# One pipeline over all expert blocks, with zeros on TensorE during the last routing

## The diff under test

The two calls of `blocks` become one loop over all 23 blocks on TensorE, ScalarE and VectorE. The late table's steps on VectorE are cut by `yield` and run one at a time between the steps of the first blocks. VectorE makes the shared expert's first half (`gate_hidden`, `add_shared`) earlier in its order, and TensorE runs `down_step(0)` before the last `ranks`. The sync engine reads the table rows into registers before it waits for the scatters. Thirteen matmuls of a tile of zeros (128x128, into a bank that the next block overwrites) stand in TensorE's order, in groups of 3, 4, 2 and 4.

```diff
@@ -276,17 +276,28 @@
                 if p == 1:
                     clear(4)
 
-            for n in range(BLOCKS):
+            def find(n):
                 late = n >= EARLY
-                if n == 0 or n == EARLY:
-                    sp.wait_ge(table_ready, 1 + late)
-                    for done, batches in zip(scattered, (SEEN, B - SEEN)[:1 + late]):
-                        sp.wait_ge(done, 16 * batches * TOP_K)
+                row = n - EARLY * late
+                return sp.value_load(table[late][row:row + 1, 0:1]).with_bounds(min_val=0, max_val=CANDIDATES)
+
+            def gather(n, c):
                 if n >= IN_FLIGHT:
                     sp.wait_ge(y_out[n % IN_FLIGHT], 16 * (n // IN_FLIGHT))
-                row = n - EARLY * late
-                c = sp.value_load(table[late][row:row + 1, 0:1], min_val=0, max_val=CANDIDATES)
                 sp.dma_start(xg[n % IN_FLIGHT][:], xs[bass.ds(c * P, P), :]).then_inc(in_xg[n % IN_FLIGHT], 16)
+
+            sp.wait_ge(table_ready, 1)
+            found = [find(n) for n in range(EARLY)]
+            sp.wait_ge(scattered[0], 16 * SEEN * TOP_K)
+            for n in range(EARLY):
+                gather(n, found[n])
+            sp.wait_ge(table_ready, 2)
+            found += [find(n) for n in range(EARLY, IN_FLIGHT)]
+            sp.wait_ge(scattered[1], 16 * (B - SEEN) * TOP_K)
+            for n in range(EARLY, IN_FLIGHT):
+                gather(n, found[n])
+            for n in range(IN_FLIGHT, BLOCKS):
+                gather(n, find(n))
 
             for i in range(IN_FLIGHT):
                 sp.wait_ge(y_out[i], 16 * len(range(i, BLOCKS, IN_FLIGHT)))
@@ -545,6 +556,17 @@
                                        down_sb[:, cols], start=(c == 0), stop=(c == 1))
                 mm.then_inc(d_done, 1)
 
+            def block_expert(n):
+                late = n >= EARLY
+                row = n - EARLY * late
+                if n == EARLY:
+                    pe.wait_ge(table_ready, 2)
+                return pe.value_load(table[late][row:row + 1, 1:2]).with_bounds(min_val=0, max_val=E_ROUTED)
+
+            def stay_warm(times):
+                for _ in range(times):
+                    pe.matmul(s_bank[0][:, 0:P], warm[:], warm[:], start=True, stop=True)
+
             last = PAIRS - 1
             use = XT_USES + B - 1
             transposes(13, 1)
@@ -566,16 +588,17 @@
             out_project(B - 1, use + 1)
             logits(3)
             gate_up(0, 1)
+            pe.wait_ge(table_ready, 1)
+            experts = {n: block_expert(n) for n in range(2)}
+            pe.wait_ge(h_done, 1)
+            stay_warm(3)
             x2_transposes(LAST)
             pe.wait_ge(ez_ready, 4)
             ranks(3)
+            stay_warm(4)
             logits(LAST)
-
-
-            def block_expert(n):
-                late = n >= EARLY
-                row = n - EARLY * late
-                return pe.value_load(table[late][row:row + 1, 1:2], min_val=0, max_val=E_ROUTED)
+            stay_warm(2)
+
 
             def block_transpose(n):
 
@@ -619,40 +642,30 @@
                                    down_sb[:, bass.ds(e * I_FFN + c * P, P)], start=(c == 0), stop=(c == 1))
                 mm.then_inc(yb_done, 1)
 
-            def blocks(first, end):
-
-                experts = {first: block_expert(first)}
-                block_transpose(first)
-                block_transpose(first + 1)
-                block_gate_up(first, experts[first])
-                experts[first + 1] = block_expert(first + 1)
-                for n in range(first, end):
-                    if n + 2 < end:
-                        block_transpose(n + 2)
-                    if n + 1 < end:
-                        block_gate_up(n + 1, experts[n + 1])
-                    if n + 2 < end:
-                        experts[n + 2] = block_expert(n + 2)
-                    if n == BLOCKS - 1:
-                        pe.wait_ge(xglo_ready, BLOCKS)
-                        gate_up(1, 0)
-                    if n > first:
-                        block_down(n - 1, experts.pop(n - 1))
-                    elif not first:
-                        pe.wait_ge(in_down, 16)
-                        down_step(0)
-                    block_hidden_transpose(n)
-                    if n == BLOCKS - 1:
-                        pe.wait_ge(hid_ready, BLOCKS)
-                        gate_up(1, 1)
-                block_down(end - 1, experts[end - 1])
-
+            block_transpose(0)
+            block_transpose(1)
+            stay_warm(4)
+            pe.wait_ge(in_down, 16)
+            down_step(0)
             pe.wait_ge(ez_ready, LAST + 1)
             ranks(LAST)
-            pe.wait_ge(table_ready, 1)
-            blocks(0, EARLY)
-            pe.wait_ge(table_ready, 2)
-            blocks(EARLY, BLOCKS)
+            block_gate_up(0, experts[0])
+            for n in range(BLOCKS):
+                if n + 2 < BLOCKS:
+                    block_transpose(n + 2)
+                if n + 1 < BLOCKS:
+                    block_gate_up(n + 1, experts[n + 1])
+                else:
+                    pe.wait_ge(xglo_ready, BLOCKS)
+                    gate_up(1, 0)
+                if n + 2 < BLOCKS:
+                    experts[n + 2] = block_expert(n + 2)
+                if n:
+                    block_down(n - 1, experts.pop(n - 1))
+                block_hidden_transpose(n)
+            pe.wait_ge(hid_ready, BLOCKS)
+            gate_up(1, 1)
+            block_down(BLOCKS - 1, experts[BLOCKS - 1])
             pe.wait_ge(counts_read, 2)
             down_step(1)
 
@@ -818,24 +831,18 @@
                     act.wait_ge(y_out[n % IN_FLIGHT], 16 * (n // IN_FLIGHT))
                 act.activation(y_sb[n % IN_FLIGHT][:], y_bank[:, 0:P], ACT.Copy, scale=xg[n % IN_FLIGHT][:, P + 1:P + 2]).then_inc(y_ready, 1)
 
-            def blocks(first, end):
-
-                block_hi(first)
-                block_hi(first + 1)
-                block_silu(first)
-                for n in range(first, end):
-                    if n + 2 < end:
-                        block_hi(n + 2)
-                    if n + 1 < end:
-                        block_silu(n + 1)
-                    if n > first:
-                        block_y(n - 1)
-                    if n == BLOCKS - 1:
-                        silu(0)
-                block_y(end - 1)
-
-            blocks(0, EARLY)
-            blocks(EARLY, BLOCKS)
+            block_hi(0)
+            block_hi(1)
+            block_silu(0)
+            for n in range(BLOCKS):
+                if n + 2 < BLOCKS:
+                    block_hi(n + 2)
+                if n + 1 < BLOCKS:
+                    block_silu(n + 1)
+                if n:
+                    block_y(n - 1)
+            silu(0)
+            block_y(BLOCKS - 1)
             silu(1)
             for i in range(IN_FLIGHT):
                 act.wait_ge(y_out[i], 16 * len(range(i, BLOCKS, IN_FLIGHT)))
@@ -1018,6 +1025,7 @@
                     yield
                     dve.wait_ge(counts_read, 2)
                     dve.tensor_tensor(exists[:], exists[:], early[:], ALU.subtract).then_inc(table_step, 1)
+                    yield
                 else:
                     dve.scalar_tensor_tensor(full[:].rearrange(by_expert, e=E_ROUTED), count, 0.5 - P, edges.rearrange(by_expert, e=E_ROUTED),
                                              ALU.add, ALU.is_gt).then_inc(counts_read, 1)
@@ -1174,6 +1186,7 @@
             run(first_table, 1)
             copy_pt(15, 3)
             finish(norm)
+            gate_hidden(0)
             copy_o(15, 3)
             x2_lo(3)
             finish(first_table)
@@ -1187,9 +1200,7 @@
             finish(weight_steps(3))
             x2_lo(LAST)
             place(3)
-            gate_hidden(0)
-            finish(choose_steps(LAST))
-            finish(weight_steps(LAST))
+            gate_hidden(1)
 
             def block_lo(n):
                 dve.wait_ge(xghi_ready, n + 1)
@@ -1209,30 +1220,31 @@
                 dve.tensor_copy(hidT[n % 2][:].rearrange("p c t -> p (c t)"),
                                 hT_bank[:, 0:I_FFN]).then_inc(hidT_ready, 1)
 
-            def blocks(first, end):
-
-                block_lo(first)
-                block_lo(first + 1)
-                if not first:
-                    place(LAST)
-                    gate_hidden(1)
-                block_hidden(first)
-                for n in range(first, end):
-                    if n > first:
-                        block_hidT(n - 1)
-                    if n + 2 < end:
-                        block_lo(n + 2)
-                    if n + 1 < end:
-                        block_hidden(n + 1)
-                    if n == 0:
-                        add_shared(0)
-                        finish(table_steps(1))
-                    if n == BLOCKS - 1:
-                        hidden(0)
-                block_hidT(end - 1)
-
-            blocks(0, EARLY)
```

(26 more changed lines are left out.)

## The program it belongs to

```python
shared = (silu(x @ shared_gate.T) * (x @ shared_up.T)) @ shared_down.T
probs = sigmoid(x @ router_w.T + routing_bias)
scores, indices = top_k(probs, 2)              # 2 of 8 experts for each token
scores = scores / sum(scores)
g = silu(einsum('th,ehi->tei', x, gate_w))     # i = 256
u = einsum('th,ehi->tei', x, up_w)
combined = einsum('tei,eih,te->th', g * u, down_w, w)   # w: scores put at indices
out = x_before + tanh(g_ffn) * (shared + combined)
...
```

## Where the time went without the edit

| | |
|---|---|
| time, three runs | 206.56, 202.44, 203.22 us (median 203.22) |
| profiled execution, its own time | 202.16 us |
| its span in the trace | 200.4 us |
| TensorE matmul busy | 168.6 us (84%) |
| VectorE busy | 132.8 us (66%) |
| ScalarE busy | 107.5 us (54%) |
| GpSimd busy | 111.0 us (55%) |
| share of the chain that ended last | TensorE 61%, VectorE 13%, issue 8%, DMA 7% |

### Profiler output for the unedited kernel

The page is one execution under the profiler, slowest core; times in us unless marked ns, Lnnn a source line. Parts: engine busy times, 40 slices in busy tenths (PEclk is TensorE's granted clock), DMA queues, the critical chain, the costliest instruction groups (busy, mean ns, idle before and its releaser), DMA issues.

```text
span 200.4 us, 4721 instructions
## 1 busy us (share of the span) xinstructions
PE 168.6 (84%) x1400; PEld 140.9 (70%) x1400; DVE 132.8 (66%) x609; ACT 107.5 (54%) x399; POOL 111.0 (55%) x146
## 2 busy tenths in 40 slices
PE   7898789799998999998999988728686999999510
PEld 7786569697888988797978776626564776778410
DVE  1576998648885868876877886685643666663325
ACT  3468789268677457872686853115143555554200
POOL 5069889826795447757068765643054265555300
PEclk9999999999999999999999999985999999999995
DMA  5899980800000000010000000121022112221063
GB/s 152 254 390 400 406 330 26 344 10 11 7 3 13 2 3 27 18 40 0 3 0 18 14 29 17 41 68 51 3 73 80 40 47 70 53 66 34 6 190 126
DMA packets 10984, 17.35 MB, mean 87 GB/s; under 512 B 1947, under 2 KB 6817, under 8 KB 10832
## 3 DMA queue, kind: packets, MB, share of 16 engines
q1 hardware_dynamic: 9072, 14.02, 20.7%
q0 software_dynamic: 1312, 2.25, 3.7%
q10 hardware_dynamic: 576, 0.79, 1.1%
HBM read 9.99 MB, written 7.51 MB: 87 GB/s over the span
## 4 chain that ended last, share of the span: by engine, by line
PE 61%; DVE 13%; issue 8%; DMA 7%; ACT 4%; POOL 4%; SPq 2%; POOLq 0%; DVEq 0%; ACTq 0%
PE misc L383 7%; PE pt L618 7%; PE o_bank L372 7%; PE s_even L347 5%; PE pt L357 4%; DMA wv_raw<-wvT 4%; PE proj_q L304 3%; DVE probs L900 2%; ACT probs L687 2%; PE pt L607 2%; PE proj_k L304 2%; DMA probs<-ys 2%; PE proj_q L306 2%; PE proj_q L305 2%; PE proj_k L306 2%
## 5 line engine op out<-in xcount | busy, mean ns | idle before, releaser
L687 ACT ACTIVATE probs<-probs,negmax 128x128 f32<-128x128 f32 x128 | 49.9, 392 | 9.3 <-DVE negmax L900 9.3
L1286 POOL TENSOR_TENSOR probs<-probs,rinv 128x512 f32<-128x512 f32 x32 | 33.2, 1047 | 27.0 <-DVE rinv L914 26.8
L1391 POOL DMA_INDIRECT ys<-probsT,xg x23 | 22.6, 983 | 27.4 <-ACT probsT L819 16.8
L687 ACT ACTIVATION_READ_ACCUMULATOR probs<-probs,negmax 128x1 f32 x128 | 24.2, 189 | 0.0
L347 PE MATMUL s_even<-kT,qT 64*128 64x128 f32 x128 | 18.3, 284 | 3.1 <-issue 3.1
L1316 POOL DMA_INDIRECT xs<-xrow,slot x16 | 16.3, 1018 | 8.3 <-DVE slot L1006 4.3
L900 DVE CUSTOM_DVE_ANT_0 probs<-s_even,mask 128x128 f32<-128x128 f32 x64 | 17.8, 278 | 4.5 <-issue 4.5
L618 PEld LDWEIGHTS pt<-down_sb,v 128*128 128x128 f32 x92 | 12.1, 190 | 11.3 <-issue 11.3
L618 PE MATMUL pt<-down_sb,v 128*128 x92 | 16.2, 298 | 3.7 <-DVE v L1209 2.3
L347 PEld LDWEIGHTS s_even<-kT,qT 64*128 64x128 f32 x128 | 15.4, 187 | 5.4 <-issue 4.7
L347 PE MATMUL s_odd<-kT,qT 64*128 64x128 f32 x128 | 18.5, 285 | 0.0
(11 more groups left out here) (268 smaller groups left out, 453.7 us busy)
## 6 DMA issues: line engine op xcount, KB each, us to landing
xs<-pad SPq DMA_DIRECT2D x5, 858.0 KB, 5.5
xg<-xs SPq DMA_DIRECT2D x23, 66.0 KB
down_sb<-down SPq DMA_DIRECT2D x1, 1152.0 KB, 8.0
gu_raw<-gu SPq DMA_DIRECT2D x3, 256.0 KB, 6.6
wk_raw<-wkT SPq DMA_DIRECT2D x2, 256.0 KB, 5.2
wq_raw<-wqT SPq DMA_DIRECT2D x2, 256.0 KB, 6.7
mask<-mask SPq DMA_DIRECT2D x8, 64.0 KB, 2.2
wv_raw<-wvT SPq DMA_DIRECT2D x2, 256.0 KB, 7.1
```

What stands on the lines that cost most here:

```text
L687: e = act.activation(probs[:, r, l, :], probs[:, r, l, :], ACT.Exp, bias=negmax[:, r, l:l + 1], scale=-1.0, accum_out=rowsum[:, r, l:l + 1])
L1286: pool.tensor_tensor(quad, quad, rinv[:, r, 4 * u:4 * u + 4].unsqueeze(2).to_broadcast([P, 4, P]), ALU.mult).then_inc(norm_done, 1)
L1391: pool.indirect_dma_start(out=ys, out_offset=bass.IndirectOffsetOnAxis(ap=xg[n % IN_FLIGHT][:, P:P + 1].bitcast(U32), axis=0), in_=y_sb[n ...
```

## Measured

Faster: a run takes 2.8% less time than it did.

The changed kernel takes 197.32 us (median of ten runs, 195.97 to 199.36), the kernel before 203.05 us (ten runs): the ratio is 0.9716, 95% interval 0.9679 to 0.9754. The change is faster by 5.7 us; 195.8 us was forecast. Executions that took over 1.5% longer than the fastest of their kernel are called slow: the ratios leave them out, the medians do not, and the trace of the kernel before with zeros added is of such a one.

A forecast was written before the change was run, and what follows sets the result against it. TensorE was taken to set the end, with gains only between 133 and 156 us: 4.7 to the first down product plus 3.6 for the drain, 8.3, less 0.7 and 0.3, net about 7 from 203.22, giving 195.8 us, range 193.0 to 199.4.

The forecast's parts named there:

- The late table stands ahead of the first block's hidden copy on VectorE: VectorE, first block: cutting the table and making the shared half earlier moves the first down product from 144.71 to about 140, 4.7 us.
- The zeros and the moved shared down product hold the clock: TensorE, last batch's routing: zeros and the shared down product moved into the wait should hold the clock for most of it.
- the half rate costs the shared down product about 1 us: TensorE, shared down product: 2.05 us, about 1 us more than at full rate; the first two blocks' gate and up products pay too.
- No drain: Pipeline after five blocks: 11.8 us from 144.71 to 156.49, where five periods are 8.2 us, so 3.6 us to win.
- the late table's rows, which come late: Block 5's gather: the last scatter comes only about 1 us earlier, so its rows may be some 0.7 us late.
- The shared hidden products ahead of an attention copy: Early order: the shared hidden products move ahead of an attention copy, costing perhaps 0.3 us.
- The stretch from the sixth block's down product on (156.49 us before) is shifted whole: Even stretch of expert blocks behind 156.49 us: it is shifted whole, so the net gain of about 7 us is all on the path.

## Review

### Why the prediction was right, and where it failed

The main cause of the gain is the new order of the first blocks. With the shared expert's first half made early and the late table cut into steps, the first block's down product starts 20.62 us, not 25.41 us, behind an unchanged attention product: 4.79 us, forecast as 4.7. With this order alone (and the sync engine's early table reads), without zeros, without the one loop, and with the table loads as they were, the kernel took 199.06 us, 0.979 of the kernel before (0.969 to 0.989): some 4 us. No run splits this order into its pieces. With the one loop and the zeros added to it the kernel took 195.29 us on the same chip, another 3.8 us; that the diff also drops instructions behind the table loads then cost about 2 us (195.29 with them kept, 197.32 for the changed kernel; on one chip 195.03 with TensorE's kept, 197.04 without). These about make up the 5.7 us.

Point by point, as the prediction put it:

- *The late table stands ahead of the first block's hidden copy on VectorE; with it cut into steps and the shared half earlier the first down product starts at about 140.* Right in size: it started at 140.98, in an execution that was already 1.06 us later in an unchanged stage ahead of it. But the cutting didn't take the table out of the way: its last step (140.34) still stands right ahead of that copy (140.42). It starts 6.1 us earlier, 17.21 for 23.30 us behind the unchanged attention product, because the shared expert's down product, for which VectorE waited first, runs 5.6 us earlier and is added behind the table's first step.
- *The zeros and the moved shared down product hold the clock; the half rate costs the shared down product about 1 us.* The clock was 1.00 where it had been 0.72 and 0.50. But the term was mis-sized. By the timelines the shared expert's down product took 2.23 us before (2.05 as the chain counts it) and 1.95 us after; at a clock of 1.00 throughout it takes 1.95 to 2.02 us, at 0.50 3.76 us, so before it ran mostly near the full rate and lost 0.2 to 0.3 us, not 1. The half rate fell on the first two blocks' gate and up products ahead of it, which the prediction named but did not price: five of the six stood on the chain with 0.43 us each, 0.23 at the full rate. And the zeros aren't shown to be the cause: added alone to the kernel before they held the clock and left the time at 1.0022 (0.9973 to 1.0071) of it, and without them the changed kernel took 195.78 us (0.9606, 0.9406 to 0.9806), not more. In the trace of that run the clock stayed at 1.00; in the trace with the order alone, also without zeros, it fell, and the first down product came 1.5 to 1.7 us later than in the new order with zeros. Whether they save anything on average stays open.
- *No drain: 3.6 us, less some 0.7 for the late table's rows, which come late.* Five blocks take 9.23 instead of 11.78 us: 2.55. The rows of the first late block come 1.15 us after they are wanted; with that added back the drain is worth 3.7, so it is the 0.7 that was too small. Its reason was wrong too: the prediction had these rows wait for the last scatter, but the sync engine waited for the late table, read three of its rows from 140.54 us on and sent the gather at 141.72 without a further wait, and that took 2.82 us to land. (A period is 1.61 us, not 1.65: the product at 161.45 in the chain starts at 161.31.) With the drain alone put back into the changed kernel five blocks take 11.15 us, yet the time is only 0.7 us longer (198.06), inside the interval, since the stretch behind it gets shorter.
- *The shared hidden products ahead of an attention copy: 0.3 us.* Right in size: the output projection behind that copy starts 6.56 us behind the unchanged attention product, 6.18 before.
- *The stretch from the sixth block's down product on (156.49 us before) is shifted whole.* This step failed. From the sixth to the last down product the changed kernel takes 32.05 us for 30.26 before. The prediction overlooked that the diff also writes the limits of the table loads in another way, so that the two instructions behind each load are gone. Between pauses a block is then faster (1.55 us for 1.61), but four times the results of TensorE's matmuls reach the other engines some 0.8 us or more after the end of their records, and a step takes 2.36 to 2.99 us, with no wait for a gather in it. With the old limits on both engines the stretch takes 29.29 us without a pause and the kernel 195.29 us; on TensorE alone 195.03 us (0.9575, 0.946 to 0.969); on the sync engine alone the pauses stay (31.88 us, 197.04 us; all four runs, from 195.74 us up, lie above all four with TensorE's limits, up to 195.65 us). Twelve instead of eight gather buffers don't take them away (32.83 us, 198.18 us).

Sum: 7.3 us were forecast for the sixth block before the later stretch (8.3 less 1.0; 203.22 less 7.3 is 195.9, not 195.8), 7.34 came. That it fits so well is partly luck: the first block gained 0.4 us more than its terms (4.79 for 4.7 less 0.3), the next five 0.35 less (2.55 for 3.6 less 0.7). 1.79 were lost behind it, which the range of 193.0 to 199.4 us could hold. The medians differ by 5.73 us. How a load without the two instructions behind it delays what TensorE signals is not shown; that the pauses come with the two gone from TensorE, and neither with the sync engine's nor with the gathers, is.

### What to carry to other kernels

When two halves of a pipeline are joined, look first at what stands ahead of the first item on each in-order engine: here that brought the first block 4.8 us forward, and one loop instead of two the next five blocks 2.6 us. Read a diff for instructions that vanish as well as for those that move: a load into a register with and without its limit instructions is a different program. With the 23 pairs kept on TensorE alone the changed kernel took 195.0 us, with as many kept on the sync engine alone 197.0 us on the same chip. Try filler matmuls alone: thirteen of them held the clock in the kernel before through the last routing and left its time at 1.0022 of what it was.

### What the hardware showed that was not expected

With 23 pairs of limit instructions fewer on TensorE, three to five times in the 15 steps from the sixth to the 21st block its results came about 0.8 or 1.4 us late (steps of 2.3 to 2.5 and 3.0 us instead of 1.55), with records of its matmuls that look undisturbed and loads that take 0.30 us as always. The two instructions of a pair take 151 and 18 ns by their records. In the five traces with the pairs on TensorE the only long steps, one each in three of them, hold a wait for a gather (0.35, 1.06 and 1.34 us).

Without zeros, the same order up to the first blocks had the clock at 1.00 in the trace of one kernel and, in the trace of another that differs in the loop and the table loads, falling in one window (0.80 on average) and at 0.50 from then on; TensorE had been busy for 0.46 and 0.30 us of the window from 131 to 132 us. The Trainium skill, "TensorE: Matmul & The Clock Gate", section "What's actually happening", says that the moment at which the clock changes differs from run to run of one kernel. Agreeing with it, the mean granted clock in four executions of that second kernel was 0.945, 0.953, 0.963 and 0.975; the two traces are of different kernels and can't show it alone.
